# The ends of a feed-forward network and of eight experts, worked by halves of the tokens

**Profile.** How to read it: one execution, slowest core, us unless ns; L and a number is a source line. 1 busy time by engine, 2 the same in 40 slices (tenths; PEclk the granted TensorE clock), 3 DMA queues, 4 the chain that set the end, 5 groups by cost and what they waited for, 6 DMA issues and landing times.

```text
span 1435.4 us, 24144 instructions
## 1 busy us (share of the span) xinstructions
PE 1342.3 (94%) x10078; PEld 1152.6 (80%) x10078; DVE 970.9 (68%) x1703; ACT 775.6 (54%) x1259; POOL 207.1 (14%) x103
## 2 busy tenths in 40 slices
PE   9999999999999889888799999789999999998798
PEld 8999543799633587787698999769899999987786
DVE  8745777745777767566667767776677767767454
ACT  3445888535888555454545554634445554436344
POOL 0110776100586200002001000001000000000100
PEclk9999999999999999999899999899999999998899
DMA  9456364135464123045233453063454555132200
GB/s 355 108 199 189 99 188 122 67 132 166 132 188 131 61 84 121 1 152 199 90 153 135 159 184 133 23 242 129 139 196 167 178 191 194 67 158 96 78 1 23
DMA packets 30835, 194.82 MB, mean 136 GB/s; under 512 B 4211, under 2 KB 4339, under 8 KB 14726
## 3 DMA queue, kind: packets, MB, share of 16 engines
q1 hardware_dynamic: 30726, 193.27, 39.6%
HBM read 183.03 MB, written 3.93 MB: 130 GB/s over the span
## 4 chain that ended last, share of the span: by engine, by line
PE 73%; DVE 15%; ACT 6%; POOL 3%; issue 2%; DMA 0%; DVEq 0%; SPq 0%; ACTq 0%
PE PS L358 56%; PE PS L979 6%; PE PS L988 5%; PE PS L363 3%; DVE WL L301 3%; POOL WK L1174 2%; PE PS L619 1%; POOL WL L308 1%; DVE SM L535 1%; ACT WH L294 1%; ACT WK L1337 1%; DVE GS L485 1%; ACT GS L481 1%; DVE WK L1810 1%; DVE WK L2683 1%
## 5 line engine op out<-in xcount | busy, mean ns | idle before, releaser
L301 DVE TENSOR_TENSOR WL<-w,WH 128x768 fp32r<-128x768 f32 x373 | 356.6, 967 | 204.2 <-ACT WH L294 201.3
L294 ACT ACTIVATE WH<-w 128x768 fp32r<-128x768 f32 x381 | 315.6, 840 | 256.4 <-PE PS L358 242.4
L358 PE MATMUL PS<-XS,WH 128*128 128x256 f32 x2292 | 420.8, 286 | 14.5 <-DVE XS L485 7.4
L358 PEld LDWEIGHTS PS<-XS,WH 128*128 128x128 f32 x2292 | 358.4, 191 | 18.8 <-issue 11.4
L358 PE MATMUL PS<-XS,WL 128*128 128x256 f32 x1146 | 325.6, 284 | 0.0
L358 PEld LDWEIGHTS PS<-XS,WL 128*128 128x128 f32 x1146 | 219.3, 191 | 0.0
L1112 DVE TENSOR_TENSOR WK<-PS,WK 128x1024 f32<-128x1024 f32 x128 | 156.6, 1223 | 55.5 <-ACT PS L1056 54.5
L1174 POOL TENSOR_TENSOR WK<-WK 128x1024 f32<-128x1024 f32 x64 | 152.6, 2388 | 207.9 <-ACT WK L1053 207.9
L358 PE MATMUL PS<-WH,GS 128*128 128x256 f32 x864 | 161.1, 284 | 4.6 <-issue 1.4
L1056 ACT ACTIVATE PS<-PS 128x1024 f32<-128x1024 f32 x128 | 129.5, 1011 | 34.3 <-PE PS L979 34.3
L358 PEld LDWEIGHTS PS<-WH,GS 128*128 128x128 f32 x864 | 135.9, 190 | 7.7 <-issue 4.5
(11 more groups left out here) (271 smaller groups left out, 2000.3 us busy)
## 6 DMA issues: line engine op xcount, KB each, us to landing
w<-f2W_in SPq DMA_DIRECT2D x40, 1152.0 KB, 5.5
w<-Wrel_in SPq DMA_DIRECT2D x12, 1152.0 KB, 7.3
WK<-qrep_in SPq DMA_DIRECT2D x16, 768.0 KB, 5.6
w<-f1Wi_in SPq DMA_DIRECT2D x8, 1152.0 KB, 5.1
w<-f1Wo_in SPq DMA_DIRECT2D x8, 1152.0 KB, 5.1
w<-f3Wqkv_in SPq DMA_DIRECT2D x6, 1152.0 KB, 14.1
RT<-qg_rows SPq DMA_DIRECT2D x16, 384.0 KB, 6.4
RT<-AS SPq DMA_DIRECT2D x32, 192.0 KB, 6.6
```

Source lines behind the costliest of these rows:

```text
L294: A.e.activation(w_hi(i), w_raw(i), ACT.Copy).then_inc(*hi("w", i))
L301: V.e.tensor_tensor(w_lo(i), w_raw(i), w_hi(i), ALU.subtract).then_inc(*lo("w", i))
L358: ins = T.e.matmul(o, l, r, start=i == 0 and first, stop=i == n - 1 and last, skip_group_check=lint)
```

**Old kernel.**

| What | Value |
|---|---|
| Time, median of 3 runs | 1433.06 us (1428.75 to 1434.76) |
| Profiled execution, time and span | 1437.31 us, span 1435.4 us |
| PE busy | 1342.3 us (94%) |
| DVE busy | 970.9 us (68%) |
| ACT busy | 775.6 us (54%) |
| POOL busy | 207.1 us (14%) |
| Share of the chain that ended last | PE 73%, DVE 15%, ACT 6%, POOL 3%, issue 2% |
| Stretch 646 to 655 us (first network's end) | PE busy 5.68, DVE 6.27, ACT 2.60 us; granted clock 0.81 |
| Stretch 877 to 889 us (experts' end) | PE busy 9.50, DVE 9.05, ACT 5.19 us; granted clock 1.00 |

**Reference program.**

```python
# the end of L0's feed-forward network
h = gelu(n2 @ W1 + bf1)          # 256 x 384
x = x + h_attn + h @ W2 + bf2    # 256 x 768: "closing product" h @ W2

# L1 graph attention: begins with a norm and a product
n  = (x - mean(x)) * rsqrt(var(x) + 1e-5)   # over each token's 768 features
xl = n @ W1g                                 # 256 x 1024: "next product"

# L1's experts: x = x + sum over e of gate[:, e] * (gelu(n @ Wi[e].T + bi[e]) @ Wo[e].T + bo[e])
# L2 graph attention: norm of x, then xl = n @ W1g2, again 256 x 1024
```

**Modification.** Both closing products are worked half by half: first all three column thirds of half 0, then those of half 1 (`pe_halves`). While half 1 is multiplied, half 0 is added, normed (in two pieces of columns), and its turns are placed on TensorE ahead of the last third of half 1; its splits are done by half too (`halves_act`, `halves_vec`). The next product (`pe_xl`) begins with the first two blocks of half 0; the turns of half 1 stand in the middle of the second block. The remaining blocks follow in the order of `XL_AT`. The filler products at both places are left out. The lower parts of the third and fourth tile of both next products' weights are made by GpSimd in place of VectorE. GpSimd's additions to x behind the first network wait for the norm as before. Both places use the same helpers. The diff, cut where the second place repeats the first:

```diff
--- before.py
+++ after.py
@@ -64,14 +64,14 @@
...
-            ("g1W1", "g1W1", None, 8, "V"), ("g1Wr1", "g1Wr1", None, 8, "V"),
+            ("g1W1", "g1W1", None, 8, "VVGGVVVV"), ("g1Wr1", "g1Wr1", None, 8, "V"),
-    main += [("g2W1", "g2W1", None, 8, "V"), ("g2W2", "g2W2", None, 8, "V")]
+    main += [("g2W1", "g2W1", None, 8, "VVGGVVVV"), ("g2W2", "g2W2", None, 8, "V")]
...
@@ -438,6 +438,82 @@
...
+        def pe_halves(name, t0, xs, free, before, ln, at_):
+            for m in range(2):
+                ms = slice(m * P, (m + 1) * P)
+                for c in range(0, 768, 256):
+                    if m and c == 512:
+                        half_turn(ln, 0, at_)
+                    if c % 512 == 0:
+                        b = bank_at(2 * m + c // 512, (name, c, m), free(c, m))
+                    i = t0 + c // 256
+                    T.wait_ge(low(i), "w", i)
+                    wh, wl = (v.rearrange("p (k c) -> p k c", k=3) for v in (w_hi(i), w_lo(i)))
+                    for k in range(3):
+                        if m == 0 and c == 0:
+                            before(k)
+                        x = xs(k)
+                        ins = mm(b[:, c % 512:c % 512 + 256], three_N(wh[:, k, :], wl[:, k, :], (x[0][:, ms], x[1][:, ms])),
+                                 k == 0, k == 2)
+                    ins.then_inc(*pe(name, c, m))
+                    if m:
+                        pe.also("w", i)
+        def halves_act(ln, t0):
+            feed_act(t0 + 4)
+            fetch(ln, ACT.Sqrt)
+            half_sqrt(ln, 0)
+            feed_act(t0 + 6)
+            for k in range(0, 6, 2):
+                half_upper(ln, 0, k)
+            feed_act(t0 + 7)
+            half_sqrt(ln, 1)
+            for k in range(0, 6, 2):
+                half_upper(ln, 1, k)
+        def halves_vec(ln, t0, evac):
+            feed_vec(t0 + 4)
+            for c0, c1 in ((0, 512), (512, 768)):
+                evac(0, c0, c1)
+                xstat(ln, 0, c0, c1)
+            half_ln(ln, 0)
+            half_norm(ln, 0, x3)
+            feed_vec(t0 + 6)
+            evac(1, 0, 512)
+            for k in range(0, 6, 2):
+                half_lower(ln, 0, k)
+            xstat(ln, 1, 0, 512)
+            evac(1, 512, 768)
+            xstat(ln, 1, 512, 768)
+            half_ln(ln, 1)
+            half_norm(ln, 1, x3)
+            for k in range(0, 6, 2):
+                half_lower(ln, 1, k)
+        XL_AT = {(0, 0): 4, (256, 0): 5, (0, 1): 2, (256, 1): 3, (512, 0): 0, (512, 1): 1, (768, 0): 6, (768, 1): 7}
+        def pe_xl(name, t0, ln):
+            for c, m in XL_AT:
+                i = t0 + c // 128
+                b = bank_at(XL_AT[c, m], (name, c, m), (act, name, c, m))
+                T.wait_ge(low(i + 1), "w", i + 1)
+                wh, wl = (v.rearrange("p (t k c) -> p t k c", t=2, k=6) for v in (w_hi(i, 2), w_lo(i, 2)))
+                ms = slice(m * P, (m + 1) * P)
+                for k in range(6):
+                    if (c, m, k) == (256, 0, 3):
+                        half_turn(ln, 1, (7, 0, 1))
+                    T.wait_ge(vec, "lower", ln, m, k - k % 2)
+                    x = xs_at(k)
+                    ins = mm(b[:, 0:256], three_N(wh[:, :, k, :], wl[:, :, k, :], (x[0][:, ms], x[1][:, ms])), k == 0, k == 5)
+                ins.then_inc(*pe(name, c, m))
+                if m:
+                    for j in (i, i + 1):
+                        pe.also("w", j)
...
@@ -564,6 +640,50 @@
...
+        def half_ln(name, m, n=18):
+            V.wait_ge(vec)
+            V.e.bn_aggr(sm2((name, "ag"), 2)[:, m, :], sm((name, "st", m), n)).then_inc(*vec(name, "moments", m))
+        def half_sqrt(name, m):
+            A.wait_ge(vec, name, "moments", m)
+            A.wait_ge(cols_in, "cols")
+            A.e.activation(sm((name, "rs"), 2)[:, m:m + 1], sm2((name, "ag"), 2)[:, m, 1:2], ACT.Sqrt,
+                           bias=col("eps")).then_inc(*act(name, "sqrt", m))
+        def half_norm(name, m, src):
+            ag, rs = sm2((name, "ag"), 2), sm((name, "rs"), 2)
+            V.wait_ge(act, name, "sqrt", m)
+            V.e.reciprocal(rs[:, m:m + 1], rs[:, m:m + 1]).then_inc(*vec())
+            V.wait_ge(vec)
+            for i, (c0, c1) in enumerate(((0, 256), (256, D))):
+                V.e.tensor_scalar(xn3[:, m, c0:c1], src[:, m, c0:c1], ag[:, m, 0:1], rs[:, m:m + 1],
+                                  ALU.subtract, ALU.mult).then_inc(*vec(name, m, i))
+        def half_turn(name, m, at_):
+            for k in range(0, 6, 2):
+                b = bank_at(at_[k // 2], (name + "T", m, k), (vec, "lower", name, m, k))
+                if k < 4:
+                    T.wait_ge(vec, name, m, k // 2)
+                for j in range(2):
+                    ins = tr(b[:, j * P:(j + 1) * P], xn3[:, m, (k + j) * P:(k + j + 1) * P])
+                ins.then_inc(*pe(name + "T", m, k))
+        def half_of_x(name, m, k):
+            return ps(name + "T", m, k)[:, 0:256].rearrange("p (k n) -> p k n", k=2)
+        def half_upper(name, m, k):
+            A.wait_ge(pe, name + "T", m, k)
+            act_upper(XSv[:, 0, k:k + 2, m * P:(m + 1) * P], half_of_x(name, m, k), name, m, k)
+        def half_lower(name, m, k):
+            V.wait_ge(pe, name + "T", m, k)
+            vec_lower(XSv[:, 1, k:k + 2, m * P:(m + 1) * P], half_of_x(name, m, k),
+                      XSv[:, 0, k:k + 2, m * P:(m + 1) * P], name, m, k)
+            if m:
+                vec.also("lower", name, k)
...
@@ -1499,8 +1619,8 @@
             pe_to_T("nT1", xn3, KT, lambda m: T.wait_ge(vec, "f0c", m), lambda k: [(vec if k == 2 else act, "nT1", k)])
             pe_gemm_T("f0u", fw1, 0, 3, xs_at, lambda f: (act, "gelu", "f0", f),
                       lambda k: T.wait_ge(vec, "lower", "nT1", k - k % 2))
-            pe_gemm_N("f0d", fw1 + 3, 3, 768, gh_at(0), lambda c, m: (vec, "f0d", c - c % 512, m),
-                      lambda k: T.wait_ge(vec, "lower", "gelu", "f0", k))
+            pe_halves("f0d", fw1 + 3, gh_at(0), lambda c, m: (vec, "f0d", c, m),
+                      lambda k: T.wait_ge(vec, "lower", "gelu", "f0", k), "g1a", (4, 5, 6))
         def affine_act(name, g, be, after=None):
@@ -1572,7 +1692,7 @@
                 act_upper(GH[0][:, 0, k, :], gtmp[:, k, :], "gelu", "f0", k)
             act_gemm(fw1, 3, gelu)
-            act_gemm_N("f0d", fw1 + 3, 3, 768)
+            halves_act("g1a", fw1 + 3)
         def l0ffn_vec():
             feed_vec(fq + NPAIR - 1)
@@ -1678,14 +1798,13 @@
             V.wait_ge(vec)
             V.e.tensor_tensor(x3, x3, bcast2("f0bf2"), ALU.add).then_inc(*vec("f0x"))
-            def down(name, m, c0, c1):
-                V.wait_ge(pe, name, c1 - 256, m)
+            def down(m, c0, c1):
+                V.wait_ge(pe, "f0d", c1 - 256, m)
                 V.wait_ge(vec, "f0x")
-                V.e.tensor_tensor(x3[:, m, c0:c1], x3[:, m, c0:c1], n_out(name, c0, c1, m),
+                V.e.tensor_tensor(x3[:, m, c0:c1], x3[:, m, c0:c1], n_out("f0d", c0, c1, m),
                                   ALU.add).then_inc(*vec("f0d", c0, m))
-                xstat("g1a", m, c0, c1)
-
-            vec_gemm_N("f0d", fw1 + 3, 3, 768, down)
+            halves_vec("g1a", fw1 + 3, down)
         def l0ffn_pool():
             G.wait_ge(vec, "f0v", 512, 1)
...
@@ -2012,11 +2131,8 @@
             return lambda k: T.wait_ge(vec, "lower", name, k - k % 2)
         def l1gnn_pe():
-            warm("g1a", WARM[4])
-            xs_pe("g1a")
+            pe_xl("g1xl", w1, "g1a")
             turn[0] = 0
-            pe_gemm_N("g1xl", w1, 6, 1024, xs_at, lambda c, m: (act, "g1xl", c, m),
-                      lambda k: T.wait_ge(vec, "lower", "g1a", k - k % 2), wide=256)
             def skip(f0, f1):
                 pe_gemm_T("g1r", wr1, f0, f1, xs_at, lambda f: (act, "g1r", f), at_=(6, 7) if f0 else (3,))
@@ -2070,10 +2186,9 @@
         def xl_vec(g, name, t0, rows_):
             count = []
             feed_vec(ahead(t0))
-            for c in range(0, 1024, 256):
-                for m in range(2):
-                    xl_dots(g, name, m, c, rows_, count)
-                if c < 768:
+            for c, m in XL_AT:
+                xl_dots(g, name, m, c, rows_, count)
+                if m and c < 768:
                     feed_vec(ahead(t0 + c // 128 + 2))
             V.wait_ge(vec)
             vec.also(g.name + "rows")
...
@@ -2091,8 +2206,6 @@
                 act_copy(xl[:, m, u * 256:(u + 1) * 256], ps(name, u, m)[:, 0:256], name, u, m)
         def l1gnn_act():
-            act_sqrt("g1a")
-            xs_act("g1a")
             xl_act("g1xl", w1, g1xl)
             fetch("g1exp", ACT.Exp)
@@ -2127,8 +2240,6 @@
             lin8_feed(feed_act, wr2, [1, 2])
         def l1gnn_vec():
-            vec_ln("g1a", x3, xn3, D)
-            xs_vec("g1a")
             xl_vec(gat1, "g1xl", w1, ("g1as1", "g1ad1"))
             def skip(f0, f1):
@@ -2199,10 +2310,11 @@
             skip_out(2)
```

(25 more changed lines are left out.)

**Forecast.** TensorE waits for the norm at both ends, 9.7 and 7.6 us. Gains of 3.2 and 3.8 us, less 0.7 for GpSimd's additions, sum to 6.3 us, giving 1427 us, range 1421 to 1434.

**Outcome.** Change in run time: -0.28%.

With the change the kernel takes 1429.43 us (median of 20 runs, 1423.7 to 1435.03), against 1434.85 us before in the same comparison (20 runs). The ratio is 0.9972, with a 95% interval of 0.9960 to 0.9984: 4.0 us faster, between 2.3 and 5.7. The forecast was 1427 us, from a gain of 6.3.

A forecast was written before the change was run, and what follows sets the result against it.

The forecast's parts named there:

- The first half was to enter the next product near 649 us: Both ends: half 0 enters the next product near 649 and 883.3 us, some 5 us sooner.
- The price of 0.118 us a matmul: Products behind the norm at both ends: they run without gaps at 0.118 us a matmul.
- The experts' end was to give 3.8 us: Product behind the experts' end: it ends about 902.4 us instead of 906.15, a gain of 3.8 us.
- The wait for the weights of the third pair of column blocks: Next product at both ends: weights can't be split before the third block is over, holding TensorE some 0.8 us.
- The first end was to give 3.2 us, less 0.7 for GpSimd: Product behind the first network: ends about 668 us instead of 671.2, gaining 3.2 us; 0.7 taken off for GpSimd's additions.
- GpSimd's additions were to fall on VectorE's split of just that pair of tiles: First network's end: GpSimd's additions, 8.22 us, fall beside the third column pair's weight split and cost 0.7 us.
- GpSimd's lowering was to come just in time for the second block: Next product's weights: GpSimd's lowering costs 1.79 us a tile, just in time for the second block.
- The rival, that the granted clock falls without fillers and both products begin at half speed: Both ends: clock falls, vector work collides with GpSimd, 5 us lost each, 1437 us; slower by over 0.5% had 0.09.
- The 0.81 that the rival starts from: First network's end before the change: granted clock was 0.81 from 646 to 655 us even with fillers.

The follow-up runs named there:

- both repairs: Whole change plus row g1ad1 loaded early and GpSimd's addition to half 0 made to wait for half 1's norm; ratio to the kernel before 0.9944 (0.9927 to 0.9961).
- the last repair: Against the kernel with row early and addition late: all four GpSimd additions wait until VectorE split the next product's last weight tile; ratio to before 0.9933 (0.9910 to 0.9956).

**Why the prediction was right or wrong.**

**What made the kernel faster.** The experts' end, worked by halves, is 3.42 us shorter (25.64 us against 29.06, from the end of the experts' unbroken run of matmuls to the first dots of the next product's last block). With that end alone changed the kernel was 4.2 us faster than before (ratio 0.9971, 0.9951 to 0.9992), as fast as with the whole change (0.9972, 0.9960 to 0.9984). The first network's end became 4.0 us longer (37.05 us against 33.05, from the addition of the attention to the same dots there; 4.9 against the shortest of three traces with the old end), and 3.0 us came back in the experts' run, some 120 us later, by a granted clock that no longer dropped twice. With smaller differences elsewhere (1.22 and 0.96 us) the trace is 4.6 us shorter from that addition on.

**The time, 1427 us within 1421 to 1434: it came out at 1429.43.** The forecast sum was 6.3 us, the measured gain 4.0 (2.3 to 5.7). That the time lies so near is luck: the first end lost 4.0 us where 2.5 were to be won, and 5.2 us came back in stretches that the sum did not have.

**The first half was to enter the next product near 649 us, which is 10.5 us behind the addition of the attention, and at the experts' end near 883.3, 7.4 us behind the split of the next product's first weight tile: right.** In the trace after it was 11.1 and 7.2 us. The way through addition, moments, norm, turns and splits was well read from the rows. The price of 0.118 us a matmul is a little low: the two rows it was taken from give 0.120 (19.50 us for 162, 17.33 for 144), by estimate 0.3 us over the 144 of a product.

**The experts' end was to give 3.8 us: right, 0.4 too much.** It gave 3.42 us in one pair of traces, 3.43 in two others. The wait for the weights of the third pair of column blocks, taken as 0.8 us, was 0.66.

**The first end was to give 3.2 us, less 0.7 for GpSimd: wrong, and wrong in sign; this is the step that failed.** The stretch took 37.05 us against 33.05. The step took TensorE's wait for the third pair's weights as 0.8 us at both ends. At this one it was 3.31, with 2.6 us of lower clock behind it. The split of those weights stands in VectorE's program behind dots which need the row g1ad1 (1024 numbers that they multiply the product's blocks by), and that row could be fetched only after GpSimd's additions had freed its buffer; now these stood behind two weight tiles and behind half 1's norm. With the row loaded early into memory of its own, and nothing else altered, this stretch fell by 4.45 us (37.05 to 32.60), and the kernel was 7.6 us faster than the one before (ratio 0.9947, 0.9929 to 0.9966). With GpSimd's first addition made to wait for the norm, and the row left late, it stayed at 37.43. So the row is the cause of the loss. The collision of GpSimd with half 1's norm, striking as its 3.08 us for 0.87 look, was not what held the product in the changed kernel. The row had next to no slack before either: in a second trace of the unchanged kernel the chain of waits already ran through it, with some 0.3 us lost.

**GpSimd's additions were to fall on VectorE's split of just that pair of tiles, at 0.7 us: the mechanism was right, its size and its place were not.** In the changed kernel the late row kept the two apart, and the additions hit the norm instead. Once the row was early and the additions behind the norm, they did hit the pair: 3.47 us for the two tiles, 1.83 without them, and TensorE waited 2.31 us. With the additions moved behind the product that wait fell to 0.66 us, so the term was worth 1.65 us and not 0.7. The product then ended 1.2 to 2.1 us sooner than in three traces with the old first end, so even without these obstacles the 3.2 us did not come; the rest stays unexplained.

By the Trainium skill, page "SBUF — State Buffer", section "Who interferes with whom", VectorE and GpSimd have one pair of ports in common; an instruction of VectorE with two inputs in SBUF contends there with one of GpSimd that reads SBUF, and so does one in a two-port mode, where whichever issues first holds the pair for the whole instruction. The traces agree: in the changed kernel the norm's second piece began 0.1 us behind an addition of GpSimd and ended 0.3 us behind its end, 2.05 us in place of 0.54; the subtraction of two SBUF tiles was slowed too (2.60 us for the first in place of 0.96, with both repairs), while the statistics beside GpSimd's lowering at the experts' end took 0.75 us as ever.

**GpSimd's lowering was to come just in time for the second block, at 1.79 us a tile: right.** A tile took 1.81 to 2.13 us, and TensorE waited 0.4 us for it at the experts' end and 0.8 at the first.

**The rival, that the granted clock falls without fillers and both products begin at half speed: half right.** It fell at the first end, late in the wait of 3.31 us, and cost 2.6 us there. It was also low around half 0's turns (0.56 from 640.2 to 643.6 us), from the end of a wait of 2.95 us for half 0's norm; that probably makes up the 0.6 us by which the first half came late, but no run at this end was without that drop. It did not fall at the experts' end, where pauses stayed short. The 0.81 that the rival starts from was itself an accident of one trace: in a second one of the same kernel, fillers and all, the same stretch shows 1.00 and the product began 0.9 us sooner. The rival did not see the other side either: the clock also drops where TensorE never pauses. The kernel before takes 107.88 and 107.90 us for its experts' run in two traces, and 104.85 in the one with nothing but the first end's fillers taken out. So the 3 us that the changed kernel wins in that run need no work by halves, and they were in no term of the forecast.

**What stays open.** Why the drops are gone. Taking out the fillers is one candidate, with a single trace; against it, a kernel with the change and two repairs, which has no fillers at this place either, showed one drop (106.35 us). The other is where the evenly spaced times at which the clock changes fall against the start of the run: by that all eleven traces fall in order, and it differs between executions of one kernel. The timed ratio with the first end alone (0.9968, 0.9946 to 0.9990) is better than its trace (0.9 us shorter) explains; its executions had a mean granted clock of 0.975 against 0.971 for the kernel before beside them, by estimate 6.7 us, so some clock probably comes back on average too.

**What to carry to other kernels.**

When work is moved forward, look not only at the engines on the path but at every transfer whose wait for a free buffer sat in the slack: here a row that had always come late cost at most 0.3 us until the product began some 4 us sooner. Follow it through the program order of the engine that reads it, since what waits behind it (weights for TensorE) is what gets delayed. Repair one cause at a time and read the same stretch between two fixed landmarks: each of three repairs showed the next obstacle, while whole times of 1430 us, with runs spread over 6 to 13 us, could hardly tell them apart. Take the trace before twice: in two traces of the same kernel this stretch differed by 0.6 us, and what was gained by the last repair reads as 2.1 us against the one and 1.5 against the other.

**What the runs showed of the hardware.**

TensorE's granted clock dropped to half (1.2 of 2.4 GHz) inside a run of 864 matmuls without a gap. In both traces of the kernel before, and in that of the kernel with the experts' end alone changed, this happened twice, 11 us and 35 us into the run, for about 3.4 us each; the run then took 107.88 to 107.90 us against 104.83 to 104.85 in the six traces without a drop. Two more had one drop, 11.4 and 11.5 us into the run, and took 106.35 and 106.36 us. The clock changes only at evenly spaced times, and the number of drops went with how soon behind the run's start the next such time came: 0.66 to 0.79 us in the three traces with two drops, 1.13 and 1.25 us with one, less than 0.5 or more than 3 us with none. That place is not the same in every execution, so one trace of each kernel can't tell what a difference of 3 us in unchanged code comes from.

Whether fillers pay is open too. At the first end the trace without them had a stretch 0.6 to 1.5 us longer than three with eight of them (33.65 us against 33.05, 32.47 and 32.18), and an experts' run 3.05 us shorter.

An instruction of VectorE beside one of GpSimd can take over three times as long: the norm's 128 x 512 piece took 2.05 us beside an addition of GpSimd and 0.54 alone. Both pieces together took 3.08, 3.12 and 3.21 us in three kernels, 0.87 alone, and 1.36 to 1.60 in three others, where the smaller piece fell beside GpSimd's lowering of a weight tile and the larger beside nothing.
